# Attention probabilities turned in 32x32 blocks by VectorE, and sums over V in 16 array tiles

## The edit

VectorE's transpose of 32x32 blocks works from SBUF to SBUF, on every unit; the transposes on TensorE and the copies from PSUM on ScalarE and VectorE are gone. Since only the blocks are turned, each 32-partition quadrant holds all keys of its 32 queries, 32 keys at a time. V is therefore loaded into each of the four quadrants (four DMAs instead of one), and the sums over V become 64 matmuls of 32 rows x 32 columns with 128 moving columns for each half batch, instead of 4 of 128 rows x 32 columns with 512. Quadrant a writes PSUM bank a of four, and the split into high and low parts reads across the four banks. TensorE's waits for the sums are put ahead of the last output-projection matmul before them. Some buffers move to other places in SBUF and PSUM.

```diff
-        self.values = pair("values", [P, KVD])
+        self.values = [home(f"values{i}", [P, BLOCKS, KVD], F32, (188 + 4 * i) * KB) for i in range(2)]
...
+def at_sums(m):
+
+    return m.at_ps[:, :, 0:P].rearrange("p a (g j) -> p a g j", g=GROUPS)
+
+
+def at_blocks(t, half):
+    return t[:, 4 * half:4 * half + 4, :].rearrange("p g (a j) -> p a g j", a=BLOCKS)
...
-        src = m.v_dram[b.uses(2), :, par, :]
+        src = m.v_dram[b.uses(2), :, par, :].rearrange("(k i) n -> i k n", i=32)
         need(sp, g.values_summed, b.n * 2 - 2)
-        sp.dma_start(m.values[par][:, :], src).then_inc(g.v_loaded[par], DMA)
+        for a in range(BLOCKS):
+            sp.dma_start(m.values[par][32 * a:32 * a + 32, :, :], src).then_inc(g.v_loaded[par], DMA)
...
-    def turn_probs(b, s):
-        if not b.within(BATCHES):
-            return
-        need(pe, g.probs_ready, b.n * UNITS + s + 1)
-        need(pe, g.probsT_ready[s % 2], b.n * 4 + s // 2)
-        for j in range(GROUPS):
-            mm = nc.tensor.transpose(m.turn_ps[s % 2][:, j * P:(j + 1) * P], m.probs[s % 4][:, j, :], m.ident[:, :])
-        mm.then_inc(g.probs_turned, 1)
...
     def sum_values(b, half):
...
-        for r in range(4):
-            kv = 4 * half + r
-            mm = nc.tensor.matmul(m.at_ps[r * DH:(r + 1) * DH, :], m.values[par][:, kv * DH:(kv + 1) * DH],
-                                  flat(m.probsT[r][:, :, :]), start=True, stop=True)
+        for k in range(BLOCKS):
+            for a in range(BLOCKS):
+                rows = slice(32 * a, 32 * a + 32)
+                for r in range(4):
+                    kv = 4 * half + r
+                    mm = nc.tensor.matmul(m.at_ps[r * DH:(r + 1) * DH, a, 0:P],
+                                          m.values[b.slot(2)][rows, k, kv * DH:(kv + 1) * DH],
+                                          m.probsT[r][rows, :, 32 * k:32 * k + 32], start=(k == 0), stop=(k == BLOCKS - 1))
         mm.then_inc(g.values_summed, 1)
...
-    def copy_probsT(b, s):
-        if not b.within(BATCHES) or s % 2:
-            return
-        need(act, g.probs_turned, b.n * UNITS + s + 1)
-        need(act, g.values_summed, b.n * 2 - 1 + s // 4)
-        nc.scalar.activation(flat(m.probsT[s % 4][:, :, :]), m.turn_ps[s % 2][:, :], ACT.Copy).then_inc(g.probsT_ready[0], 1)
...
-        need(dve, g.probs_turned, b.n * UNITS + s + 1)
+    def turn_probs(b, s):
+        if not b.within(BATCHES):
+            return
+        need(dve, g.probs_ready, b.n * UNITS + s + 1)
         need(dve, g.values_summed, b.n * 2 - 1 + s // 4)
-        nc.vector.tensor_copy(flat(m.probsT[s % 4][:, :, :]), m.turn_ps[s % 2][:, :]).then_inc(g.probsT_ready[1], 1)
+        nc.vector.transpose(flat(m.probsT[s % 4][:, :, :]), flat(m.probs[s % 4][:, :, :])).then_inc(g.probs_turned, 1)
...
-        nc.scalar.activation(flat(m.atT[0][:, 4 * half:4 * half + 4, :]), m.at_ps[:, :], ACT.Copy).then_inc(g.at_hi, 1)
+        nc.scalar.activation(at_blocks(m.atT[0], half), at_sums(m), ACT.Copy).then_inc(g.at_hi, 1)
...
-        hi, lo = (flat(t[:, 4 * half:4 * half + 4, :]) for t in m.atT)
-        nc.vector.tensor_tensor(lo, m.at_ps[:, :], hi, ALU.subtract).then_inc(g.at_lo, 1)
+        hi, lo = (at_blocks(t, half) for t in m.atT)
+        nc.vector.tensor_tensor(lo, at_sums(m), hi, ALU.subtract).then_inc(g.at_lo, 1)
```

More of the change, by code:

```diff
@@ L31 @@
 DMA = 16
-HOMES = 188 * 1024
+HOMES = 200 * 1024
 TERMS = 3
@@ L38 @@
 FIRST_Q = 4
+BLOCKS = P // 32
 Q_STACK_TERMS = (0, 0, 1)
@@ L146, in __init__ @@
         self.x2_row = home("x2_row", [P, EMBED], F32, 56 * KB)
-        self.q_ring = [[sb(f"q_ring{i}_{t}", [P, 2, 2, P], F32R) for t in ("hi", "lo")] for i in range(2)]
-        self.v_out = sb("v_out", [P, 2, KVD])
-        self.moments = pair("moments", [P, P, 2])
-        self.values = pair("values", [P, KVD])
+        self.q_ring = [[home(f"q_ring{i}_{t}", [P, 2, 2, P], F32R, (192 + 4 * i + 2 * j) * KB)
+                        for j, t in enumerate(("hi", "lo"))] for i in range(2)]
+        self.moments = [home(f"moments{i}", [P, P, 2], F32, (188 + i) * KB) for i in range(2)]
+        self.v_out = home("v_out", [P, 2, KVD], F32, 190 * KB)
+        self.values = [home(f"values{i}", [P, BLOCKS, KVD], F32, (188 + 4 * i) * KB) for i in range(2)]
         self.la = sb("la", [P, KC, LR])
@@ L173, in __init__, with banks @@
         self.row_i, self.row_step, self.begun_at = sb("row_i", [P, 1], I32), sb("row_step", [P, 1]), sb("begun_at", [P, 1])
[L174 to L177, removed]
+        def banks(name, n):
+            t = ctx.enter_context(nc.psum_tensor(name, [P, n, HALF], F32))
+            return t, [t[:, i, :] for i in range(n)]
+        _, self.score_ps = banks("score_ps", 2)
+        self.at_ps, at = banks("at_ps", 4)
+        _, self.o_ps = banks("o_ps", 2)
+        self.p_ps = at[2:4] + self.o_ps
+        self.f_ps, self.turn_ps, self.u_ps = self.score_ps, at[0:2], at[2:4]
         self.moments_dram = nc.dram_tensor("moments_d", (BATCHES, P, 2), F32).ap()
@@ L213, in __init__ @@
         self.exp_done, self.inv_ready, self.probs_ready = sem("exp_done"), sem("inv_ready"), sem("probs_ready")
-        self.probs_turned, self.probsT_ready = sem("probs_turned"), [sem("probsT_by_act"), sem("probsT_by_dve")]
+        self.probs_turned = sem("probs_turned")
         self.values_summed, self.at_hi, self.at_lo = sem("values_summed"), sem("at_hi"), sem("at_lo")
@@ L471, in attention @@
             load_k_stack(Step(1))
-            load_values(Step(1))
+            sp.wait_ge(g.v_stored, PAIRS * DMA)
+            load_values(Step(0))
             store_q(LAST, 0)
@@ L476, in attention @@
             store_q(LAST, 2)
+            sp.wait_ge(g.q_stored[0], PAIRS * 4 * DMA)
+            load_values(Step(1))
             store_q(LAST, 3)
@@ L544, in sync_program @@
     load_k_stack(Step(0))
-    load_values(Step(0))
     attention_loop(sp, attention)
@@ L591, in scores, with before_values @@
         mm.then_inc(g.scored, 1)
-    def turn_probs(b, s):
+    def before_values(b, half):
         if not b.within(BATCHES):
             return
-        need(pe, g.probs_ready, b.n * UNITS + s + 1)
-        need(pe, g.probsT_ready[s % 2], b.n * 4 + s // 2)
-        for j in range(GROUPS):
-            mm = nc.tensor.transpose(m.turn_ps[s % 2][:, j * P:(j + 1) * P], m.probs[s % 4][:, j, :], m.ident[:, :])
-        mm.then_inc(g.probs_turned, 1)
+        if b.at(0) and half == 0:
+            pe.wait_ge(g.drained, ALL_GROUPS - 2)
+        if half == 0:
+            need(pe, g.v_loaded[b.slot(2)], (b.uses(2) + 1) * (BLOCKS * DMA))
+        need(pe, g.at_lo, b.n * 2 + half)
+        need(pe, g.probs_turned, b.n * UNITS + 4 * half + 4)
     def sum_values(b, half):
@@ L639, in fill, with some @@
     def fill(a, s, part):
[L640 to L643, removed]
+        summed = {(6, 0): (a, 0), (2, 0): (a + (-1), 1)}.get((s, part))
+        first, n = (12 * part, 12) if a.at(0) else (6 * s + 3 * part, 3)
+        def some(first, n):
+            if a.at(0):
+                project(LAST, FIRST_Q + s, first, n)
+            else:
+                out_projection(a + (-1), first, n)
+        some(first, n - 1)
+        if summed:
+            before_values(*summed)
+        some(first + n - 1, 1)
     def attention(a):
@@ L652, in attention @@
                 sum_values(a + (-1), 1)
-            turn_probs(*unit_of(a, s - 2))
             if a.at(BATCHES) and s == 5:
@@ L663, in turn_x2 @@
             if b.at(0):
-                pe.wait_ge(g.probsT_ready[f], BATCHES * 4)
+                pe.wait_ge(g.at_lo, BATCHES * 2)
             need(pe, g.x2_lo, b.n * 2 + f - 1)
@@ L829, in attention @@
                 at_high(a + (-1), 1)
-            copy_probsT(*unit_of(a, s - 2))
             if a.at(0) and 2 <= s:
@@ L1032, in inverse_sums @@
         nc.vector.reciprocal(m.inv_sum[:, s, :], m.row_sum[:, s, :]).then_inc(g.inv_ready, 1)
-    def copy_probsT(b, s):
-        if not b.within(BATCHES) or s % 2 == 0:
+    def turn_probs(b, s):
+        if not b.within(BATCHES):
             return
-        need(dve, g.probs_turned, b.n * UNITS + s + 1)
+        need(dve, g.probs_ready, b.n * UNITS + s + 1)
         need(dve, g.values_summed, b.n * 2 - 1 + s // 4)
-        nc.vector.tensor_copy(flat(m.probsT[s % 4][:, :, :]), m.turn_ps[s % 2][:, :]).then_inc(g.probsT_ready[1], 1)
+        nc.vector.transpose(flat(m.probsT[s % 4][:, :, :]), flat(m.probs[s % 4][:, :, :])).then_inc(g.probs_turned, 1)
     def at_low(b, half):
@@ L1061, in attention @@
             maxima(a, s)
+            if a.at(0):
+                drain_low(LAST, FIRST_Q + s - 1)
+            if a.at(1) and s == 0:
+                drain_low(LAST, PAIR_GROUPS - 1)
             inverse_sums(*unit_of(a, s - 1))
@@ L1069, in attention @@
                 at_low(a + (-1), 1)
-            copy_probsT(*unit_of(a, s - 2))
+            turn_probs(*unit_of(a, s - 2))
             if a.at(0):
-                drain_low(LAST, FIRST_Q + s - 1)
```

(2 more changed lines are left out.)

## The program it belongs to

```python
Q = query @ Wq + bq          # query = layernorm(x), 128 x 1024 per batch
K = key @ Wk + bk            # key = value = ctx, 128 x 256 per batch
V = value @ Wv + bv
...
scores = jnp.einsum('bhgqd,bhkd->bhgqk', Q, K) * scale
w = jax.nn.softmax(scores, axis=-1)
y = jnp.einsum('bhgqk,bhkd->bhgqd', w, V)
y = y.transpose(0, 3, 1, 2, 4).reshape(B, S, EMBED)
return y @ Wo + bo
...
x = x + jnp.tanh(g_xattn[0]) * attention(layernorm(x), ctx, ctx)
x = x + jnp.tanh(g_ffn[0]) * ffn(layernorm(x))
```

## Baseline

| what | value |
|---|---|
| median of the timed runs | 1739.46 us |
| the profiled execution, device time / span of its profile | 1738.25 us / 1736.5 us |
| busy share of the span: TensorE matmul, weight load, VectorE, ScalarE, GpSimd | 97%, 82%, 54%, 41%, 29% |
| share of TensorE in the chain that ended last | 94% |
| starts of three successive sums over V (one each half batch) | 907.02, 917.33, 927.57 us |
| stretch from 760 to 1220 us: TensorE, VectorE, ScalarE busy | 459.69, 313.38, 334.43 us of 460 |
| the same stretch: granted TensorE clock, DMA share, rate | 1.00, 0.59, 155 GB/s |

### Its profile

The page is one execution under the profiler, slowest core; times in us unless marked ns, Lnnn a source line. Parts: engine busy times, 40 slices in busy tenths (PEclk is TensorE's granted clock), DMA queues, the critical chain, the costliest instruction groups (busy, mean ns, idle before and its releaser), DMA issues.

```text
span 1736.5 us, 33865 instructions
## 1 busy us (share of the span) xinstructions
PE 1685.5 (97%) x11136; PEld 1429.5 (82%) x11136; DVE 942.5 (54%) x1893; ACT 710.7 (41%) x2627; POOL 510.7 (29%) x409
## 2 busy tenths in 40 slices
PE   3999999999999799999999999999999999999999
PEld 3999999999999777777777777777677777777776
DVE  4754444444543366666666666666654444444442
ACT  3222222222222477777777777777721111111110
POOL 3322112211221355555555555555510000000000
PEclk8899999999999899999999999999999999999999
DMA  7565566556554955566665555566522222222220
GB/s 263 182 218 161 173 200 191 168 169 209 180 169 134 264 148 146 155 157 157 156 163 155 145 145 145 156 156 157 185 96 72 73 72 72 72 73 72 72 73 37
DMA packets 156068, 251.34 MB, mean 145 GB/s; under 512 B 18465, under 2 KB 106657, under 8 KB 156034
## 3 DMA queue, kind: packets, MB, share of 16 engines
q1 hardware_dynamic: 155458, 250.63, 49.3%
q10 hardware_dynamic: 576, 0.26, 0.1%
HBM read 171.13 MB, written 79.72 MB: 144 GB/s over the span
## 4 chain that ended last, share of the span: by engine, by line
PE 94%; DVE 2%; DMA 2%; ACT 1%; issue 0%; SPq 0%; POOL 0%; ACTq 0%; DVEq 0%
PE bank L575 31%; PE bank L697 21%; PE bank L634 21%; PE bank L599 7%; PE bank L588 6%; PE bank L615 4%; PE bank L668 2%; PE bank L681 2%; PE bank L704 2%; PE bank L703 1%; DMA k_stack<-keys 1%; DMA moments_d<-mean_var 0%; DMA moments<-moments_d 0%; DVE wide_lo L883 0%; DMA cT_raw<-in_ctx 0%
## 5 line engine op out<-in xcount | busy, mean ns | idle before, releaser
L800 ACT ACTIVATE probs<-bank,neg_max 128x128 f32<-128x128 f32 x1024 | 362.8, 366 | 195.1 <-DVE neg_max L1026 194.8
L1249 POOL TENSOR_TENSOR probs<-probs,inv_sum 128x512 f32<-128x512 f32 x256 | 268.7, 1050 | 351.0 <-DVE inv_sum L1032 351.0
L575 PE MATMUL bank<-xT_hi,wide_hi 128*128 128x256 f32 x1024 | 292.6, 286 | 13.2 <-DVE k_out_lo L923 13.2
L575 PE MATMUL bank<-xT_hi,wide_lo 128*128 128x256 f32 x1024 | 291.3, 285 | 0.0
L575 PE MATMUL bank<-xT_lo,wide_hi 128*128 128x256 f32 x1024 | 291.3, 284 | 0.0
L1023 DVE TENSOR_REDUCE row_max<-bank 128x4 f32<-128x512 f32 x256 | 175.9, 687 | 106.1 <-PE bank L588 105.9
L575 PEld LDWEIGHTS bank<-xT_hi,wide_hi 128*128 128x128 f32 x1024 | 198.3, 194 | 13.4 <-DVE k_out_lo L923 13.4
L800 ACT ACTIVATION_READ_ACCUMULATOR probs<-bank,neg_max 128x1 f32 x1024 | 207.7, 203 | 0.0
L767 ACT ACTIVATE q_ring_hi<-bank,bq_col 128x256 fp32r<-128x256 f32 x128 | 60.7, 475 | 337.4 <-PE bank L575 332.8
L575 PEld LDWEIGHTS bank<-xT_hi,wide_lo 128*128 128x128 f32 x1024 | 198.3, 194 | 0.0
L575 PEld LDWEIGHTS bank<-xT_lo,wide_hi 128*128 128x128 f32 x1024 | 198.2, 194 | 0.0
(11 more groups left out here) (122 smaller groups left out, 3616.1 us busy)
## 6 DMA issues: line engine op xcount, KB each, us to landing
q_stack<-queries SPq DMA_DIRECT2D x96, 512.0 KB, 6.9
cT_raw<-in_ctx SPq DMA_DIRECT2D x32, 512.0 KB, 6.4
x_nat<-in_x SPq DMA_DIRECT2D x32, 512.0 KB, 6.6
raw_x<-in_x_t SPq DMA_DIRECT2D x32, 512.0 KB, 6.9
queries<-q_ring_hi SPq DMA_DIRECT2D x64, 256.0 KB, 2.6
queries<-q_ring_lo SPq DMA_DIRECT2D x64, 256.0 KB, 2.9
raw_x<-in_x SPq DMA_DIRECT2D x32, 512.0 KB, 8.7
attended<-x_out SPq DMA_DIRECT2D x32, 512.0 KB, 8.0
```

The lines of the kernel that those rows point to most:

```text
L575: mm = nc.tensor.matmul(out, weights, data, start=(r == 0), stop=(r == GROUP_MM - 1))
L800: ins = nc.scalar.activation(m.probs[s % 4][:, j, :], m.score_ps[s % 2][:, j * P:(j + 1) * P], ACT.Exp, bias=m.neg_max[:, s, j:j + 1], sca ...
L1249: nc.gpsimd.tensor_tensor(m.probs[s % 4][:, :, :], m.probs[s % 4][:, :, :], m.inv_sum[:, s, :].unsqueeze(2).broadcast_to([P, GROUPS, P]), ...
```

## Forecast, written ahead of the run

TensorE, busy throughout attention, was taken to set the pace: 64 halves of 10.25 us. Its work fell 0.5 us per half (32 us), waits gave back 0.25 us (16 us), giving 1723 us, range 1675 to 1810 us.

## Timing with the edit

The edit cost 4.2% of the run time.

The kernel after takes 1811.65 us (median of 4 runs, 1806.98 to 1818.27) against 1739.28 us for the kernel before (4 runs): a ratio of 1.042, 95% interval 1.038 to 1.046. It is 72 us slower. The forecast was 1723 us, in a range from 1675 to 1810 us.

The account below looks back on a forecast made before the run.

Parts of the forecast that it names:

- What TensorE gains from losing the transposes: Attention, TensorE: without transposes and with a faster matmul behind them, a unit gives back about 0.43 us, a half 1.7 us.
- What the small sums cost: Sums over V on TensorE: 128 weight-load and matmul pairs per half take 2.2 us, replacing old sums of about 1.0 us.
- The strongest counter-case named: Sums over V: at 30 ns a pair they take 3.8 us, kernel about 1825 us; slower by over 0.2%: chance 0.41.
- What VectorE pays for a turn: Attention, VectorE: a 128x512 pass every unit at 0.69 us, +1.4 us on some 7.0 us busy per half; still fits.
- The larger loads of V: Loads of V in attention: they have room in a DMA share of 0.59.
- What the waits give back: Attention: maxima come late behind split and turn, TensorE waits for exponentials; 0.25 us per half, 16 us given back.
- TensorE's own sum: Attention: TensorE's added and removed work nets 2.2 - 2.7 = -0.5 us per half, -32 us in all.

## Looking back

### Why the prediction was wrong

**The main cause.** The change makes the kernel 72 us slower because of one short VectorE instruction that the forecast passed over. The negation of the row maxima (128x4, usually 0.17 us) takes 2.2 us once per batch, because GpSimd's bias addition (2.37 us) holds it off. The turn of a unit stands behind it on VectorE, so TensorE waits 1.44 us ahead of the sums over V. In two batches of three, wait and small sums together take the granted clock from 1.00 to 0.50 for about 6 us. It takes both: with the wait kept and the sums put back in the old form, the clock stayed at 1.00 and the kernel took 1739.8 us. With the meeting of negation and bias addition removed, the change as a whole is a gain of 1.1%. Two edits did so: the negation as a reduction (without its scale factor) with GpSimd unchanged gave 1720.1 us (below, the mended kernel), and the bias addition cut to 32 columns with the negation unchanged gave 1720.2 us, against 1739.3 us before and 1811.7 us after. The clock from 760 to 1220 us was 0.99 in both, 0.90 in the kernel after.

Why the delay reaches TensorE only after the change is in part argued. Before, the copy of the turned unit behind the negation ended 0.15 us before the sum that needed it. After, the negation is held off for longer (2.21 us, 1.47 us before) and TensorE's work between two sums is shorter (a unit takes 1.84 us, 2.28 us before). The change also moved TensorE's wait ahead of one more projection matmul, which can account for about 0.23 us of the 1.44 us, the distance of two such matmuls. No run separates these parts.

On the holding off, the Trainium skill (SBUF — State Buffer, section "Who interferes with whom") says that GpSimd shares a pair of SBUF ports with those VectorE instructions that use two pairs, as a tensor_scalar can. Whichever issues first takes the pair for its whole instruction while the other stands still; a tensor_reduce never takes part on this chip. The runs agree: the tensor_scalar, issued 0.19 us behind the addition, took 2.21 us and the tensor_reduce 0.16 us. They show the times and not the ports.

**What TensorE gains from losing the transposes: right.** The forecast took 0.43 us a unit; a unit went from 2.28 to 1.84 us, 0.44 us less.

**What the small sums cost: right, on the careful side.** The forecast put 128 pairs of weight load and matmul at 2.2 us, from a floor of 1.0 us and a burst rate of 20 ns a pair. They took 1.83 us at a granted clock of 1.00, 14 ns a pair. The strongest counter-case named, 30 ns a pair and 1825 us, came near the measured 1811.7 us by another road; the pairs were not slow.

**What VectorE pays for a turn: right.** The 0.69 us of the copy was used, and the turn took 0.68 to 0.70 us. The larger loads of V had room, as forecast: no wait of TensorE for them is listed between 760 and 1220 us.

**What the waits give back: this term failed.** The forecast gave 0.25 us per half batch, 16 us in all, a figure worked out from no row, for maxima that come late behind the split, so that TensorE would wait for exponentials. Both size and path were wrong: TensorE waited for the turned unit ahead of the sums, 28.9 us between 760 and 1220 us, and the trace of that stretch lists no wait for exponentials. From the 19.35 us of a batch without the meeting to the 22.8 us with it, the waits and the clock cost 3.4 us a batch, 1.7 us per half. The mended kernel loses another 0.35 us per half against TensorE's own sum (worked out below). The batches in which the clock did not fall took 20.9 to 21.1 us, so the wait accounts for about 1.6 us of a batch and the lower clock for the rest. The step missing was to look at VectorE's shortest instructions for one that sometimes takes long: 1.47 us against 0.17 us stood in the trace of the kernel before. It was harmless there, since the kernel before with the reduction in its place took 1734.0 us, in one run, beside 1738.0 us.

**The clock was left out.** The forecast carried a clock of 1.00 over from before and priced waits at their length. In the 16 of 24 batches in which the clock fell, the lower clock brought some 2.6 us on top of the wait (23.6 us against 20.9 to 21.1 us).

**Where the rest of the gain is.** TensorE's own sum is 8 x 0.44 - 2 x 0.83 = 1.9 us per batch, 59 us in all, and the mended kernel gains 19 us. Its steady batch takes 19.35 us instead of 20.55 us, 38 us over 32 batches, so the other 0.7 us of each is lost in pieces too short to be listed as waits. The largest is the last projection matmul ahead of every second series of sums, 0.50 us behind the one before it instead of 0.23 us. That all of it is waiting is not shown. Near the beginning and the end of attention the mended kernel has what the kernel before does not: three idle stretches of TensorE on its own instructions, of 4.0, 5.45 and 0.57 us, and a wait of 2.8 us for the last projections, 12.8 us together. The clock falls behind some of these: over the whole kernel it is 0.983 in the mean, 0.989 before. That the mended kernel, at 1720 us, lies next to the forecast of 1723 us is luck in good part: TensorE's own sum gave back 59 us where 32 us were forecast, and the waits and stops took some 40 us where 16 us were.

### What to carry to other kernels

When work is moved to VectorE, list every other VectorE instruction there that shares a queue with it and meets a long GpSimd instruction, and look at the longest case, not the mean; one of 0.17 us that is sometimes 1.5 us is a wait that has not yet found its victim. A wait of TensorE next to a stretch of small matmuls is to be priced with the clock that it may cost. And work cut into many small instructions can leave the engine waiting for instructions, so look at the instruction queue's bytes before and after.

### What the runs showed of the hardware that was not expected

- 64 matmuls of 32 rows x 32 columns x 128 moving columns (128 pairs in the trace) take 1.83 us behind one another at a granted clock of 1.00, 14 ns a pair. The Trainium skill (TensorE: Matmul & The Clock Gate, section "Back-to-back issue gap") gives an issue floor of about 25 ns for a matmul; spread over the 16 tiles, this case goes below it, and the measurement decides.
- Neither 1.45 us of waiting with 1.0 us of sums in the old form, nor 1.9 us of small sums without a wait, lowered the clock in the steady state. The wait with 1.9 us of the old form did in 4 of 20 cases, and the wait with 1.9 us of the small form in 16 of 24. Why the form matters is open.
- More instructions can stop TensorE by themselves. The instruction queue carried 0.33 MB before and 0.49 MB after, and after the change TensorE stood still on its own instructions for 5.9 and 4.6 us, at the beginning and at the end of attention. With the sums put back in the old form the queue carried 0.31 MB, and no such stop came. With the small sums issued twice it carried 3.03 MB, with such stops in nearly every batch, and the kernel took 438 us more.
